# The dt projection of a Mamba-style mixer in four column tiles of 128x32, moved into the preceding scan

## The edit

The sixteen products of dt, each with 72 weight columns, become sixteen with 32 weight columns, of which the four column positions in turn add up four partial sums at partitions 0, 32, 64 and 96 of one bank. ScalarE copies the bank to rN, and one f32 product with a 0/1 matrix (step "dc") adds the four parts and spreads them to the three row groups that c1 reads. For every chunk but the first, dt stands in the last step of the preceding scan, ahead of its D and Y products, and dc behind them; rN, now 128 rows high, serves both uses.

```diff
--- before.py
+++ after.py
@@ main_steps, tail_steps
+    fill[3][0].append(("dt", m))
+    fill[3][1].append(("dc", m))
     return out + scan_steps(m - 1, fill)
...
-    out += [("dt", m), ("c1", m), ("b", m, 0)] + gate[0]
+    if m == 0:
+        out += [("dt", m), ("dc", m)]
+    out += [("c1", m), ("b", m, 0)] + gate[0]
@@ bank_free
     if kind == "dt":
+        return "dte", a[0] + 1
+    if kind == "dc":
         return "dtr", a[0] + 1
@@ tiles
-        wdt = ST("wdt", [128, KI * RW], BF16)
+        wdt = ST("wdt", [128, KI * 32], BF16)
...
-        rN = ST("rN", [RW, CH], F32)
+        rN = ST("rN", [128, CH], F32)
@@ pe_prog
                     for k in range(KI):
-                        mm = e.matmul(pb[0:RW, :], wdt[:, k * RW:(k + 1) * RW],
+                        p0 = k % 4 * 32
+                        mm = e.matmul(pb[p0:p0 + 32, :], wdt[:, k * 32:(k + 1) * 32],
                                       xc[m % 2][:, k * CH:(k + 1) * CH],
-                                      start=(k == 0), stop=(k == KI - 1))
+                                      start=(k < 4), stop=(k >= KI - 4))
                     mm.then_inc(sem["big"], 1)
+                elif kind == "dc":
+                    m = s[1]
+                    e.wait_ge(sem["dte"], m + 1)
+                    e.matmul(bigbank(s)[0:RW, :], sum4[:], rN[:], start=True, stop=True
+                             ).then_inc(sem["big"], 1)
@@ act_prog
+                elif kind == "dt":
+                    m = s[1]
+                    e.wait_ge(sem["big"], NBIG[s] + 1)
+                    if m > 0:
+                        e.wait_ge(sem["pc"], NSMALL[("ct", m - 1)] + 1)
+                        e.wait_ge(sem["es"], m)
+                    e.activation(out=rN[:], in_=bigbank(s)[:], func=AF.Copy
+                                 ).then_inc(sem["dte"], 1)
@@ dve_prog
                 elif kind == "c1":
                     m = s[1]
-                    pb = bigbank(("dt", m))
-                    e.wait_ge(sem["big"], NBIG[("dt", m)] + 1)
+                    pb = bigbank(("dc", m))
+                    e.wait_ge(sem["big"], NBIG[("dc", m)] + 1)
@@ constants
+    sum4 = np.zeros((128, RW), np.float32)
+    for c in range(4):
+        for r in (0, 32, 64):
+            for h in range(HEADS):
+                sum4[c * 32 + h, r + h] = 1.0
...
+def _dt_cols(w):
+
+    out = np.zeros((128, KI, 32), np.float32)
+    out[:, :, 0:HEADS] = w.reshape(HEADS, KI, 128).transpose(2, 1, 0)
+    return out.reshape(128, KI * 32)
```

More of the change, by code:

```diff
@@ L265 @@
 STEPS += last_steps()
-BIG = [s for s in STEPS if s[0] in ("x", "z", "dt", "b", "c", "f", "o", "g")]
+BIG = [s for s in STEPS if s[0] in ("x", "z", "dt", "dc", "b", "c", "f", "o", "g")]
 SMALL = [s for s in STEPS if s[0] in ("P1", "P2", "Bt", "G", "D", "Y", "E", "es", "ct", "gn")]
@@ L328 @@
                      ("d_param", HEADS), ("half", 2), ("b_dt", 1), ("log_a", 1),
-                     ("identf", 40)))
+                     ("identf", 40), ("sum4", RW)))
 KB_AT, KB = _places((("ident", 128), ("negr", 128), ("sel", HEADS), ("selg", 512)))
@@ L339, in build_program @@
     dWbc = nc.dram_tensor("Wbc", [8 * 128, INNER], F32, kind="ExternalInput").ap()
-    dWdt = nc.dram_tensor("Wdt", [128, KI * RW], F32, kind="ExternalInput").ap()
+    dWdt = nc.dram_tensor("Wdt", [128, KI * 32], F32, kind="ExternalInput").ap()
     dWout = nc.dram_tensor("Wout", [128, KI * D], F32, kind="ExternalInput").ap()
@@ L423, in build_program @@
         ident, negr, selg = kbs("ident"), kbs("negr"), kbs("selg", RW)
-        identf, half = kfs("identf", RW), kfs("half")
+        identf, half, sum4 = kfs("identf", RW), kfs("half"), kfs("sum4")
         cw, cb, dcol, gnw, gnb = (kfs("conv_w"), kfs("conv_b"), kfs("d_param"), kfs("gn_w"),
@@ L847, in pe_prog @@
                     for su in range(NSUB):
-                        e.matmul(pb[:, su * 40:(su + 1) * 40], rN[:, su * SUB:(su + 1) * SUB],
+                        e.matmul(pb[:, su * 40:(su + 1) * 40], rN[0:RW, su * SUB:(su + 1) * SUB],
                                  identf[:], start=True, stop=True)
@@ L1249, in dve_prog @@
                         e.wait_ge(sem["es"], m)
-                    e.tensor_scalar(out=rN[:], in0=rB[:], scalar1=acol[:], scalar2=None,
+                    e.tensor_scalar(out=rN[0:RW, :], in0=rB[:], scalar1=acol[:], scalar2=None,
                                     op0=ALU.mult).then_inc(sem["dta"], 1)
@@ L1256, in dve_prog @@
                         sl = slice(su * SUB, (su + 1) * SUB)
-                        e.tensor_tensor_scan(out=rS[:, sl], data0=onesr[:], data1=rN[:, sl],
+                        e.tensor_tensor_scan(out=rS[:, sl], data0=onesr[:], data1=rN[0:RW, sl],
                                              initial=0.0, op0=ALU.mult, op1=ALU.add
@@ L1263, in dve_prog @@
                     e.wait_ge(sem["ss"], NSUB * (m + 1))
-                    e.tensor_sub(out=rN[:], in0=rA[:], in1=rS[:]).then_inc(sem["nx0"], 1)
+                    e.tensor_sub(out=rN[0:RW, :], in0=rA[:], in1=rS[:]).then_inc(sem["nx0"], 1)
                     e.wait_ge(sem["nx0"], m + 1)
@@ L1458, in _consts @@
     half = (np.arange(128)[:, None] // 64 == np.arange(2)[None, :]).astype(np.float32)
-    return dict(ident=ident, identf=identf, negr=negr, sel=sel, selg=selg, half=half)
+    sum4 = np.zeros((128, RW), np.float32)
[3 more added lines that the diff above has]
+                sum4[c * 32 + h, r + h] = 1.0
+    return dict(ident=ident, identf=identf, negr=negr, sel=sel, selg=selg, half=half,
+                sum4=sum4)
 def _packed(places, width, parts, dtype):
@@ L1514 @@
             wbc.reshape(8, 128, KI, 128).transpose(0, 3, 2, 1).reshape(8 * 128, INNER)),
-        Wdt=np.ascontiguousarray(
-            _rows(L0_attn_Wdt).reshape(RW, KI, 128).transpose(2, 1, 0).reshape(128, KI * RW)),
+        Wdt=_dt_cols(L0_attn_Wdt),
         Wout=_tiles(L0_attn_Wout), Wf=_tiles(L0_ffn_weight),
```

## What the kernel has to compute

```python
x = input_tensor @ Wx.T                      # 1024 -> 2048
z = input_tensor @ Wz.T
x = _silu(_causal_conv(x, conv_w, conv_b))
b = (x @ Wb.T).reshape(bsz, seq, HEADS, STATE)     # 8 heads, state 64
c = (x @ Wc.T).reshape(bsz, seq, HEADS, STATE)
dt = jax.nn.softplus(x @ Wdt.T + b_dt)             # Wdt is 8 x 2048
y = _ssd_scan(x, b, c, dt, -jnp.exp(log_a)) + d_param * x
yn = group_norm(y) * gn_w + gn_b
out = (yn * _silu(z)) @ Wout.T
...
x = x + 0.5 * _L0_ffn_ref(_layernorm(x), L0_ffn_weight)    # sign(weight)
x = x + _L0_attn_ref(_layernorm(x), ...)
x = x + 0.5 * _L0_ffn_ref(_layernorm(x), L0_ffn_weight)
```

## The kernel as it stood

| | |
|---|---|
| time, median of 3 (lowest to highest) | 2794.31 us (2791.44 to 3086.45) |
| profiled execution, its own time | 2786.92 us |
| its span, slowest core (core 4) | 2785.4 us (cores 2772.0 to 2785.4) |
| granted TensorE clock of the cores | 0.985 to 0.988 |
| busy: PE, DVE, ACT, POOL | 94%, 71%, 50%, 17% |
| chain that ended last: PE, DVE, DMA, issue, ACT | 78%, 8%, 5%, 5%, 3% |

### Its profile

The page is one execution under the profiler, slowest core; times in us unless marked ns, Lnnn a source line. Parts: engine busy times, 40 slices in busy tenths (PEclk is TensorE's granted clock), DMA queues, the critical chain, the costliest instruction groups (busy, mean ns, idle before and its releaser), DMA issues.

```text
span 2785.4 us, 51467 instructions; the slowest of 8 cores (2772.0 to 2785.4 us)
## 1 busy us (share of the span) xinstructions
PE 2630.3 (94%) x14856; PEld 1314.9 (47%) x14856; DVE 1988.7 (71%) x3475; ACT 1390.6 (50%) x2638; POOL 475.4 (17%) x984
## 2 busy tenths in 40 slices
PE   5799999999999999999999999999987999999999
PEld 2345454545545454545545454545543444444444
DVE  4457777787877778777877877787766766766765
ACT  3465656465655656464655656465653323323320
POOL 2113122221312221221312122221311000000000
PEclk9899999999999999999999999999988999999999
DMA  8765655556466656655465545545775666667553
GB/s 140 170 145 128 134 140 140 141 133 162 130 140 149 136 122 146 144 124 150 115 157 137 132 127 133 145 121 148 188 180 155 204 189 231 185 189 234 182 159 121
DMA packets 431233, 425.46 MB, mean 153 GB/s; under 512 B 328048, under 2 KB 361072, under 8 KB 421232
## 3 DMA queue, kind: packets, MB, share of 16 engines
q1 hardware_dynamic: 395680, 251.99, 34.6%
q0 software_dynamic: 35280, 170.18, 24.0%
HBM read 223.17 MB, written 159.38 MB: 137 GB/s over the span
## 4 chain that ended last, share of the span: by engine, by line
PE 78%; DVE 8%; DMA 5%; issue 5%; ACT 3%; SPq 0%; DVEq 0%; POOL 0%; ACTq 0%; POOLq 0%
PE pb L773 25%; PE pb L829 15%; PE pb L815 15%; PE pb L798 11%; DVE acc L1225 3%; PE pb L909 2%; PE pb L913 2%; DMA uF<-ut 2%; PE pb L784 1%; PE pb L927 1%; ACT acc L1010 1%; DVE mg L1318 1%; PE pb L869 1%; PE pb L865 1%; DMA sp_z<-zst 1%
## 5 line engine op out<-in xcount | busy, mean ns | idle before, releaser
L1225 DVE SCALAR_TENSOR_TENSOR acc<-xp,kfc,acc 128x512 f32<-128x512 bf16 x768 | 568.6, 750 | 140.2 <-ACT acc L1010 77.2
L773 PE MATMUL pb<-uF,wz 128*128 128x512 bf16 x2048 | 484.8, 380 | 14.2 <-ACT zst L1030 14.2
L773 PE MATMUL pb<-uF,wx 128*128 128x512 bf16 x2048 | 477.2, 381 | 12.4 <-DMA uF<-ut 6.5
L798 PE MATMUL pb<-xc,wr 128*128 128x512 bf16 x2048 | 455.5, 382 | 9.0 <-DMA wr<-sp_wbc 9.0
L815 PE MATMUL pb<-wf,xtm 128*128 128x512 bf16 x1536 | 353.3, 379 | 0.0
L773 PEld LDWEIGHTS pb<-uF,wx 128*128 128x128 bf16 x2048 | 199.9, 98 | 261.5 <-issue 27.4
L798 PEld LDWEIGHTS pb<-xc,wr 128*128 128x128 bf16 x2048 | 199.9, 98 | 248.9 <-issue 16.7
L773 PEld LDWEIGHTS pb<-uF,wz 128*128 128x128 bf16 x2048 | 197.4, 98 | 243.8 <-issue 21.1
L829 PE MATMUL pb<-wz,wx 128*128 128x512 bf16 x1024 | 227.6, 384 | 5.8 <-DVE wx L1408 5.8
L829 PE MATMUL pb<-wz,xc 128*128 128x512 bf16 x1024 | 224.8, 382 | 5.6 <-DVE xc L1408 5.6
L678 POOL TENSOR_SCALAR Sb<-S,kfc 128x512 bf16<-128x512 f32 x256 | 172.2, 689 | 276.2 <-DVE S L1365 276.2
(11 more groups left out here) (145 smaller groups left out, 3247.6 us busy)
## 6 DMA issues: line engine op xcount, KB each, us to landing
wr<-sp_wbc POOLq DMA_DIRECT2D x120, 512.0 KB, 5.1
sp_xc<-xc SPq DMA_DIRECT2D x64, 512.0 KB, 3.5
sp_z<-zst SPq DMA_DIRECT2D x128, 256.0 KB, 2.4
sp_y<-xc SPq DMA_DIRECT2D x64, 512.0 KB, 5.3
sp_x<-xb SPq DMA_DIRECT2D x16, 1024.0 KB, 4.6
wx<-sp_y POOLq DMA_DIRECT2D x8, 2048.0 KB, 8.3
wx<-sp_z POOLq DMA_DIRECT2D x8, 2048.0 KB, 12.1
xc<-sp_y POOLq DMA_DIRECT2D x8, 2048.0 KB, 8.2
```

What stands on the lines that cost most here:

```text
L773: mm = e.matmul(pb[:], w_[:, lo:lo + 128], uF[:, k * CH:(k + 1) * CH], start=(k == 0), stop=(k == KD - 1))
L798: mm = e.matmul(pb[:], wr[:, lo + k * 128:lo + (k + 1) * 128], xc[m % 2][:, k * CH:(k + 1) * CH], start=(k == 0), stop=(k == KI - 1))
L1225: e.scalar_tensor_tensor(out=acc[ot % 2][:], in0=xp[:, lo + k:lo + k + CH], scalar=cw[:, ot * 4 + k:ot * 4 + k + 1], in1=acc[ot % 2][:], o ...
```

## Measured

Slower: a run takes 2.7% more time than it did.

The changed kernel takes 2871.91 us against 2793.19 us for the kernel before (medians of 4), a ratio of 1.027 with a 95% interval of 1.023 to 1.031, or 79 us slower. In some executions of this program the cores of one die run at a lower clock and the time is longer; the ratios and the times of the experiments leave these out, and where few others remain they are given singly. The profiled execution has a span of 2870.5 us, again on core 4.

What follows compares the result with a forecast made beforehand. The prediction took TensorE, busy 94% of the span, as the bound. About 0.6 us for each of 14 chunks, 8 us, less 1 or 2 in the last chunk, gave 2794 + 7 = 2801 us, range 2784 to 2826.

Steps and rivals of the forecast that it cites:

- dt in column tiles costs about 0.9 to 1.3 us: TensorE's dt, now 3.45 us: at least 0.86 us if four column tiles run abreast, perhaps 1.3 with weight loads.
- the saving turns into a wait at es: Behind Y, TensorE has only dc and 10.7 us of b, then waits for es; the removed 3.45 us becomes this wait.
- this chain takes about 14 us "whatever dt costs": From the end of Y through normalisations, transposing DMA, c2, scan and exp to es: about 14 us, not passing through dt.
- TensorE would wait some 2.3 us and nothing more: At es, after dc and the b products: a wait of some 2.3 us, which also hides the f32 dc.
- dt ahead of D costs 0.5 to 0.9 us: dt before D moves the end of Y and all behind it by 0.5 to 0.9 us, about 0.45 us being hidden.
- the last chunk gives 1 or 2 us back: The last chunk has no next layer norm to wait for, so it returns 1 or 2 us of the delay.
- serial column tiles, 2836 us: Way to miss: column tiles run one after another, dt pushes Y by 3 us, 14 times, giving 2836 us.
- a chain that gives way, 2769 us: Way to miss: shorter DMA wait with earlier b, or chain otherwise giving way; 1.7 us saved in 15 chunks, 2769 us.

## Review

### Why the prediction was wrong

The prediction was 2801 us, range 2784 to 2826; the kernel took 2871.91 us, outside the range. The main cause of the 79 us: with dt gone from behind the scan's Y products, TensorE does the b tiles 2.6 us earlier, the 512 KB weight load that follows the first b tile starts 1.3 us instead of 3.9 us behind the first transposing DMA of the next chunk's layer norm, and the second of these transposes lands 8.8 us instead of 5.4 us behind the issue of the first. The product with the decay row es, which needs VectorE's work behind the transposes, then comes 16.98 us after the end of Y instead of 13.93, TensorE stands still for it for 80.7 us in all instead of 3.3, and runs on at the 1.2 GHz level. Three runs show it: the kernel before with twelve of its sixteen dt products merely left out took 2854.12 us, 60 us more than with them (ratio 1.0224, 1.0203 to 1.0244); the changed kernel with twelve needless products ahead of the first b tile took about 2811 us, 60 us less than without; and with that load, and with it those queued behind it on GpSimd, held in the changed kernel until the fourth normalisation was written, es came 13.99 us after Y again.

Point by point:

- **That dt in column tiles costs about 0.9 to 1.3 us: right.** Sixteen products took 0.98 us instead of 3.45, 3.5 times less. The Trainium skill, TensorE: Matmul & The Clock Gate, section "Measured speedup vs the span model", has 2.38 times for three column tiles; that four bring more fits with it, and no run here used three. With the switch to the column tiles ahead of them they cost 1.07 us.
- **That the saving turns into a wait at es: right, and it was the important reading.** es had almost no slack before (the b products ahead of it ended at 1023.33, its exp at 1023.34 us), and the chain through the reciprocal root, the normalisations and their transposes doesn't pass through dt.
- **That this chain takes about 14 us "whatever dt costs": wrong, and this step failed.** It doesn't need dt's result, but its transposes are slowed by weight loads that TensorE triggers. The fourth normalisation came 8.89 us behind the first transpose instead of 5.52, and the stretch from Y to es grew by 3.05 us, where none was forecast; the prediction thought only of the wait for the DMA getting shorter where b starts earlier. The trace before had both rows: four transposes issued from 1013.14 to 1021.71, and a load issued between them at 1016.98. A load that is triggered by the end of a b tile moves with that b tile, and I moved the b tile in my sum without its load.
- **That TensorE would wait some 2.3 us and nothing more: wrong twice over.** It waited 5.7 us in each of chunks 1 to 14 on average (4.0 to 11.4), and I had no term for the clock. TensorE was granted 0.50 of full speed behind the wait, and the stretch from the first pair of es products to the second took 6.17 us instead of 3.90. (The 2.3 us left some 1.1 us for the f32 sum, for which I had no row; it took 0.87.) With 24 needless products in the place of the wait, which kept the clock up in all but one chunk and left the transposes slow, the kernel took 2839.72 and 2842.53 us: the low clock is worth about 31 us.
- **That dt ahead of D costs 0.5 to 0.9 us: a little too low, and the sum took 0.6.** In nearly every chunk the last Y product starts 4.44 us behind the last z product instead of 3.47, 0.97 us more: 0.09 us before the first column tile, which the forecast had nothing for, and 0.98 us of dt, of which only 0.10 was hidden behind VectorE, where I took 0.45.
- **That the last chunk gives 1 or 2 us back: about right.** It has no next layer norm, and its stretch from Y to es went from 14.34 to 11.76 us, which with some 1.0 us more ahead of D leaves 1.6.

The sum with the measured terms: 14 chunks times (0.97 ahead of D, 3.05 from Y to es, 2.27 over the fourth b tile behind es) are 88.1 us. From the end of Y of chunk 1 to that of chunk 15 the profiled core grew by 80.4 us, so other stretches gave some 8 us back; over the whole span it grew by 85.1 us (2870.5 - 2785.4), as core 4 lost another 13 us in the stages behind the last scan, which these runs do not explain and not every core shows. The prediction's sum had only the first of these three terms, and its named ways to miss (serial column tiles, 2836 us; a chain that gives way, 2769 us) were not what happened.

How a load slows a transpose is not shown here, only that it does, and in what order they land. Before the change the second transpose was issued 2.4 us ahead of the load and landed 1.9 to 3.9 us ahead of it in chunks 1 to 14; in the changed kernel it was issued 0.2 us behind the load and landed 0.8 to 1.2 us behind it in 13 of these 14. Before the change it was the third transpose that was issued behind the load and landed 1.3 us behind it on average, where nothing waited for it. The Trainium skill, DMA: Bandwidth & Descriptors, section "Issuing engines are not separate DMA queues", says that DMAs started by scalar, sync and gpsimd run on the same 16 DMA engines and interleave. By that, SP's transposes and GpSimd's load share engines. The trace agrees as far as it goes: side by side both took longer, the second transpose 7.3 us from issue to landing instead of 4.0, the load 6.3 us instead of 4.6 (means over chunks 1 to 14).

What would have been needed besides isn't settled by these runs. Holding the load back gave 2864.97 us, because it then came too late for the fourth b tile (44.4 us of waits for weights). Column tiles and sum both in dt's old place behind Y gave 2820.34 and 2824.07 us, because the sum waits 2.36 us for a copy that stands behind the reciprocal root on ScalarE. None of the variants was faster than the kernel before.

### What to carry to other kernels

When work leaves the bounding engine ahead of a DMA that this engine triggers, the DMA moves too: list what is in flight at its new time, and whether the path that ends last waits for it. A saving that meets a wait elsewhere isn't just lost; it becomes idle time, and several microseconds of that cost a second time through the clock. Before shortening an engine's work, look at the chain that it will then wait for, and shorten that one first.

### What was not expected of the hardware

- A 512 KB load that started 1.3 us behind the first of the transposing DMAs, instead of 3.9 us, moved the landing of the second one by 2.5 to 3.4 us (fourth normalisation at 8.07 to 8.89 us instead of 5.52). A transpose issued shortly behind the load landed about 1 us behind it.
- An idle time of TensorE of 2.36 us at one place was followed by 0.50 of full clock in 8 chunks and left it at 1.00 in 6 of the same run. In the kernel before, one of 2.06 us on core 4 left the clock at 1.00, and one of 1.93 us at the same place on core 0 was followed by a granted clock of 0.66. Those of 4.0 to 11.4 us in the changed kernel were always followed by the low clock (5.47 to 6.99 us from the first pair of es products to the second, instead of 3.90, in all of chunks 1 to 14).
- Going over from 128x128 to 128x32 tiles and back costs about 0.1 us each way. The first column-tile product starts 0.31 us behind the last z product and the first D product 0.31 us behind the last column-tile product, where products of this length follow each other at 0.216 us. In between, four products each start within 0.011 us, and the fours follow each other at 0.21 to 0.23 us.
